# A selective-scan block with a routed expert layer: sigmoid, silu, softplus, 1/sqrt and expert choice rewritten

## The edit

1. Sigmoid and silu become `0.5 * (1 + tanh(x / 2))`: ScalarE writes the tanh out of PSUM, and VectorE forms `(tanh + 1) * product` with the other factor in PSUM. The 0.5 is multiplied into `w_in` and `w_fd` once at the start, on GpSimd. Caps, the Ln and Exp pairs and the GpSimd products go.
2. The softplus's logarithm is one pass over 128x2048 with a table loaded ahead of it and the other one behind it.
3. 1/sqrt is a power of -0.5 on GpSimd.
4. The expert's choice and place are worked out on tiles in the PSUM bank `aB`; two conversions are merged into the operation ahead of them, and the token counter moves to GpSimd.
5. STEPS has new positions. The expert stage is as before.

```diff
-    dve_b_stats=27, dve_b_aggr=31, dve_logits=45, dve_choice=48, dve_slot=52, pool_z=(20, 24),
-    pool_cap=(13, 20), pool_lost=(42, 50), pool_sum=(43, 51), pool_dt=(44, 52), pool_u=(50, 57), ...
+    act_e=(30, 40), act_rounded=(33, 41), act_ln=45, ... dve_z=(5, 9, 13, 16), dve_gate=(38, 44, 47, 50, 53, 57),
+    dve_choice=50, dve_slot=58, pool_lost=(39, 44), pool_sum=(51, 56), pool_dt=(56, 57), pool_u=(56, 63), ...
...
+            logits, probs, best = by_expert(aB, 0), by_expert(aB, 64), by_expert(aB, 128)
+            counts, chosen, places = by_expert(aB, 0), aB[:, NT * NE:NT * NE + NE], by_expert(aB, 128)
+            inv_sm, slot_f, over_f = aB[:, 192:192 + NT], aB[:, 192:192 + NT], aB[:, 256:256 + NT]
...
+                def rsqrt(src, scale, eps, side, moments, moved, done, c):
+                    pool.wait_ge(s[moments], c + 1)
+                    pool.sem_inc(passed_pool, 1)
+                    pool.tensor_scalar(vv[side][:, :], src, scale, eps, ALU.mult, ALU.add).then_inc(s[moved], 1)
+                    pool.wait_ge(s[moved], c + 1)
+                    pool.tensor_tensor(rs[side][:, :], vv[side][:, :], inv_sqrt[:, :], ALU.pow).then_inc(s[done], 1)
...
+                        act.activation(z[q][:, d, :], aB[:, :], ACT.Tanh, scale=0.5).then_inc(s["a_free"], 1)
...
+                    if k == at["act_ln"]:
+                        act.preload_act_table_set(LOG)
+                        act.wait_ge(s["sp_c"], 2 * c + 2)
+                        act.activation(u[q][:, :, :], u[q][:, :, :], ACT.Ln, bias=1.0).then_inc(s["sp_l"], 1)
+                        act.preload_act_table_set(EXP_TANH)
...
+                        dve.wait_ge(s["a_free"], a_count(i, f"gate{d}"))
+                        dve.wait_ge(s["a_ready"], a_count(i, f"in{d}"))
+                        dve.scalar_tensor_tensor(out=z[q][:, d, :], in0=z[q][:, d, :], scalar=1.0, in1=aB[:, :], op0=ALU.add,
+                                                 op1=ALU.mult).then_inc(s["a_free"], 1)
...
-                        act.activation(fe[(f // 2) % 2][0:w, f % 2, :], pB[0][0:w, :], ACT.Exp, scale=-1.0)
-                        act.activation(gu[0:w, f, :], pB[0][0:w, :], ACT.Copy).then_inc(p_free[0], 1)
+                        act.activation(gu[0:w, f, :], pB[0][0:w, :], ACT.Tanh, scale=0.5).then_inc(s["f_tanh"], 1)
...
+                        dve.wait_ge(s["f_tanh"], FB * c + f + 1)
+                        dve.scalar_tensor_tensor(out=gu[0:w, f, :], in0=gu[0:w, f, :], scalar=1.0, in1=pB[0][0:w, :], op0=ALU.add,
+                                                 op1=ALU.mult).then_inc(p_free[0], 1)
...
-                        dve.tensor_tensor(tmp8[:, :, :], pe_[:, :, :], pm[:, :].unsqueeze(2).broadcast_to([P, NT, NE]), ALU.is_ge).then_inc(s["rt_step"], 1)
+                        dve.tensor_tensor(best, probs, pm[:, :].unsqueeze(2).broadcast_to([P, NT, NE]), ALU.is_ge).then_inc(s["rt_step"], 1)
...
-                        dve.tensor_tensor(tmp8[:, :, :], tmp8[:, :, :], rank.unsqueeze(1).broadcast_to([P, NT, NE]), ALU.mult).then_inc(s["rt_step"], 1)
+                        dve.tensor_tensor(best, best, rank.unsqueeze(1).broadcast_to([P, NT, NE]), ALU.mult).then_inc(s["rt_step"], 1)
...
-                        dve.tensor_scalar(token[:, :], token[:, :], float(T), None, ALU.add)
...
-                        dve.tensor_scalar(over[:, :], over[:, :], float(C * (NE + 1)), NOWHERE, ALU.is_ge, ALU.mult).then_inc(s["oh_ready"], 1)
+                        dve.tensor_scalar(over[:, :], over_f, float(C * (NE + 1)), NOWHERE, ALU.is_ge, ALU.mult).then_inc(s["over_ready"], 1)
```

More of the change, by code:

```diff
@@ new lines @@
+    act_row=25, act_xlT=(33, 38), act_probs=49, act_base=50, dve_z=(5, 9, 13, 16), dve_x1=(21, 24), dve_gate=(38, 44, 47, 50, 53, 57),
+    dve_gate_up=(39, 45, 48, 51, 54, 58), dve_row=(12, 19), dve_r_stats=20, dve_r_aggr=20, dve_b_stats=28, dve_b_aggr=34, dve_logits=45,
+    dve_choice=50, dve_slot=58, pool_lost=(39, 44), pool_sum=(51, 56), pool_dt=(56, 57), pool_u=(56, 63), pool_x1x=42, pool_scatter=63,
+    pool_a_rsqrt=24, pool_p_rsqrt=28, pool_r_rsqrt=25, pool_b_rsqrt=50, act_first_fold=5, act_save=3,
@@ L139, in build @@
             work = sb("work", [P, DB, T])
-            sp_log, sp_fix = work[:, 0:2, :], work[:, 2:4, :]
+            lost = [work[:, 2:4, :], work[:, 0:2, :]]
             bc = sb("bc", [2 * NS, T])
@@ L152, in build @@
             x1n = work[:, 0:2, :].rearrange("p a (b d) -> p (a b) d", d=D)
-            fe = [sb(f"fe{i}", [P, 2, T]) for i in range(2)]
             row = sb("row", [P, NT, ROW])
@@ L159, in build @@
             ss = {s: sb(f"ss_{s}", [P, NT]) for s in "ap"}
-            lv = {s: sb(f"lv_{s}", [P, NT]) for s in "aprb"}
-            y0 = {s: sb(f"y0_{s}", [P, NT]) for s in "aprb"}
             vv = {s: sb(f"vv_{s}", [P, NT]) for s in "aprb"}
-            tt = {s: sb(f"tt_{s}", [P, NT]) for s in "aprb"}
+            inv_sqrt = sb("inv_sqrt", [P, NT])
             rs = {s: sb(f"rs_{s}", [P, NT]) for s in "aprb"}
@@ L386, in side @@
                 def side(i, par, n):
-                    if on("norm", i) and n == at["pool_a_newton"]:
-                        newton(ss["a"][:, :], 1.0 / D, RMS_EPS, "a", "a_y0", "a_newton", "a_rs", i + 2)
+                    if on("norm", i) and n == at["pool_a_rsqrt"]:
+                        rsqrt(ss["a"][:, :], 1.0 / D, RMS_EPS, "a", "a_ss", "a_vv", "a_rs", i + 2)
                     if on("route", i):
[L390 to L393, removed]
+                        if n == at["pool_r_rsqrt"]:
+                            rsqrt(mv["r"][:, :, 1], 1.0, LN_EPS, "r", "r_aggr", "r_vv", "r_rs", i - 2)
                             shifts("r", "r_rs", "r_shift", i - 2)
-                        if n == at["pool_b_newton"]:
-                            newton(mv["b"][:, :, 1], 1.0, LN_EPS, "b", "b_y0", "b_newton", "b_rs", i - 2)
+                        if n == at["pool_b_rsqrt"]:
+                            rsqrt(mv["b"][:, :, 1], 1.0, LN_EPS, "b", "b_aggr", "b_vv", "b_rs", i - 2)
                             shifts("b", "b_rs", "b_shift", i - 2)
@@ L429, in side @@
                             pool.tensor_tensor(x1[:, :, :], x1[:, :, :], xp[:, :, :], ALU.add).then_inc(s["x1x_ready"], 1)
[L430 to L438, removed]
+                        if n == at["pool_p_rsqrt"]:
+                            rsqrt(ss["p"][:, :], 1.0 / D, RMS_EPS, "p", "p_ss", "p_vv", "p_rs", c)
                     if on("route", i) and n == at["pool_scatter"]:
                         c = i - 2
-                        pool.wait_ge(s["slot_ready"], c + 1)
+                        pool.wait_ge(s["a_free"], a_count(i, "counts"))
                         pool.sem_inc(passed_pool, 1)
+                        pool.tensor_scalar(token[:, :], token[:, :], float(T), 1.0, ALU.add, ALU.mult).then_inc(s["token_moved"], 1)
                         pool.wait_ge(s["zeroed"], 16 * (S // T))
@@ L447, in side @@
                                                     oob_is_err=False).then_inc(s["scattered"], 16)
+                pool.wait_ge(s["gates_loaded"], 2 * 16)
+                pool.wait_ge(s["started"], 1)
+                pool.tensor_scalar(w_in_s[:, :, :], w_in_s[:, :, :], 0.5, 1.0, ALU.mult, ALU.mult).then_inc(s["in_halved"], 1)
+                pool.wait_ge(s["late_loaded"], 6 * 16)
+                pool.tensor_scalar(w_fd_s[:, 0:FB - 1, :], w_fd_s[:, 0:FB - 1, :], 0.5, 1.0, ALU.mult, ALU.mult)
+                pool.tensor_scalar(w_fd_s[0:FW[-1], FB - 1, :], w_fd_s[0:FW[-1], FB - 1, :], 0.5, 1.0, ALU.mult, ALU.mult).then_inc(s["down_halved"], 1)
                 iterations(pool, iteration)
@@ L456, in _ @@
                 act.wait_ge(s["started"], 1)
-                def start_rsqrt(src, scale, eps, side, ln_done, y0_done, count):
-                    act.activation(lv[side][:, :], src, ACT.Ln, bias=eps[:, 0:1], scale=scale).then_inc(s[ln_done], 1)
-                    act.wait_ge(s[ln_done], count)
-                    act.activation(y0[side][:, :], lv[side][:, :], ACT.Exp, scale=-0.5).then_inc(s[y0_done], 1)
                 def iteration(i, par):
@@ L524, in project @@
                         act.activation(hT[:, j, :], aB[:, :], ACT.Copy, scale=norm1_s[:, j:j + 1]).then_inc(s["a_free"], 1)
[L525 to L529, removed]
-                            act.wait_ge(s["a_ready"], a_count(i, f"gate{d}"))
-                            act.activation(u[q][:, d, :], aB[:, :], ACT.Exp, scale=-1.0).then_inc(s["a_free"], 1)
-                        else:
-                            if on("feed", i) and d == 0:
-                                act.wait_ge(p_free[0], p_count(0, i, "acc2"))
-                                act.wait_ge(p_free[1], p_count(1, i, "acc3"))
-                            act.wait_ge(s["a_ready"], a_count(i, f"in{d}"))
-                            act.activation(z[q][:, d, :], aB[:, :], ACT.Copy).then_inc(s["a_free"], 1)
-                    if k in at["act_sigmoid"]:
```

(121 more changed lines are left out.)

115 lines of the change are left out of this document (37 added, 78 removed).

## The computation

```python
h  = rmsnorm(x); z = (h @ w_in) * sigmoid(h @ w_gate)
dt = softplus(z @ w_dt + dt_b); B, C = split(z @ w_x)
s[t] = exp(dt[t] * A) * s[t-1] + (dt[t] * z[t]) * B[t]        # per channel and state
x1 = x + (sum_n s * C + z * Dp) @ w_out
x2 = x1 + (silu(hn @ w_fg) * (hn @ w_fu)) @ w_fd               # hn = rmsnorm(x1)
xl = layernorm(x + x2)
gates = softmax(xl @ wg); e = argmax(gates)                    # one expert, 1024 places each
out = layernorm(xl + gate * expert_e(xl))                      # an overflowing token keeps layernorm(xl)
```

## Baseline

| What | us |
|---|---|
| median of three runs | 2977.97 |
| profiled execution, its own time | 2978.89 |
| span of its trace | 2977.1 |
| VectorE busy in the span | 2455.5 (82%) |
| TensorE matmuls busy | 2380.6 (80%) |
| GpSimd busy | 2122.8 (71%) |
| ScalarE busy | 1764.3 (59%) |

### Its profile

One profiled execution on the slowest core, in us unless ns is written; L12 is line 12 of the kernel. 1 busy time (PEld: TensorE's weight loads), 2 busy tenths in 40 slices (PEclk: granted clock), 3 DMA queues, 4 the chain that ended last, 5 costly groups with the idle time before them and its releaser, 6 DMA issues. The chain is left out here.

```text
span 2977.1 us, 40009 instructions
## 1 busy us (share of the span) xinstructions
PE 2380.6 (80%) x10912; PEld 1578.3 (53%) x10912; DVE 2455.5 (82%) x3357; ACT 1764.3 (59%) x3211; POOL 2122.8 (71%) x1852
## 2 busy tenths in 40 slices
PE   5668887879796979697969796979797776699997
PEld 1345554545454545454545454545454544588896
DVE  0899899989898989899989998999999982356565
ACT  4557675747575757575757575757565533545452
POOL 2888888888888888878887878797979742123232
PEclk9779897979797979798979797989798888799998
DMA  6211101010101010101011110101111010222220
GB/s 188 75 48 38 43 22 64 23 66 22 64 23 58 30 57 30 57 31 56 31 40 48 30 57 23 65 22 65 43 37 43 29 50 14 95 76 78 94 76 33
DMA packets 84923, 152.22 MB, mean 51 GB/s; under 512 B 8876, under 2 KB 60402, under 8 KB 84672
## 3 DMA queue, kind: packets, MB, share of 16 engines
q1 hardware_dynamic: 78528, 132.83, 13.8%
q0 software_dynamic: 6144, 16.56, 1.6%
HBM read 115.38 MB, written 34.34 MB: 50 GB/s over the span
## 5 line engine op out<-in xcount | busy, mean ns | idle before, releaser
L700 DVE TENSOR_TENSOR_SCAN h<-dA,carry,ub 128x512 f32<-128x512 f32 x1024 | 1296.8, 1271 | 126.7 <-POOL ub L352 91.6
L352 POOL TENSOR_TENSOR ub<-u,b_all 128x512 f32<-128x512 f32 x1024 | 1278.3, 1275 | 50.0 <-DVE h L700 43.4
L472 ACT ACTIVATE dA<-dt,A 128x512 f32<-128x512 f32 x1024 | 693.8, 685 | 581.8 <-DVE h L700 557.0
L830 PE MATMUL hB<-cst,h 128*128 128x128 f32 x4096 | 702.0, 310 | 385.9 <-DVE h L700 263.2
L830 PEld LDWEIGHTS hB<-cst,h 128*128 128x128 f32 x4096 | 536.6, 158 | 723.3 <-issue 405.4
L685 DVE SCALAR_TENSOR_TENSOR acc<-hB,c_tok,acc 128x512 f32<-128x512 f32 x960 | 699.1, 728 | 99.8 <-PE hB L830 93.7
L1239 POOL DMA_INDIRECT out<-y,rows x64 | 73.3, 1145 | 269.1 <-DVE y L1203 254.4
L836 PE MATMUL aB<-z,w_dt_s 128*128 128x512 f32 x512 | 250.2, 613 | 6.8 <-ACT u L555 5.0
L836 PE MATMUL pB<-hnT,w_fu_s 128*128 128x512 f32 (+1 forms) x384 | 208.0, 669 | 3.8 <-DVE gu L734 3.7
L836 PE MATMUL pB<-hnT,w_fg_s 128*128 128x512 f32 (+1 forms) x384 | 209.0, 672 | 1.8 <-ACT hnT L604 1.3
L836 PE MATMUL pB<-w_fd_s,gu 128*128 128x256 f32 (+1 forms) x768 | 201.1, 393 | 8.5 <-POOL gu L362 8.2
(11 more groups left out here) (173 smaller groups left out, 4045.1 us busy)
## 6 DMA issues: line engine op xcount, KB each, us to landing
b_all<-b_scratch SPq DMA_DIRECT2D x128, 512.0 KB, 4.7
b_all<-in_w SPq DMA_DIRECT2D x16, 1024.0 KB, 7.6
slots_dram<-row SPq DMA_DIRECT2D x16, 520.0 KB, 8.1
rows<-slots_dram SPq DMA_DIRECT2D x16, 520.0 KB, 3.7
xa<-in_x SPq DMA_DIRECT2D x16, 512.0 KB, 3.9
xp<-in_x SPq DMA_DIRECT2D x16, 512.0 KB, 6.9
out<-xlT SPq DMA_DIRECT2D x16, 512.0 KB, 3.3
w_dt_s<-in_w_dt SPq DMA_DIRECT2D x1, 1024.0 KB, 7.5
```

What stands on the lines that cost most here:

```text
L352: pool.tensor_tensor(ub[n % 2][:, d, :], u[par][:, d, :], b_all[:, n % 8, :], ALU.mult).then_inc(s["ub_ready"], 1)
L472: act.activation(dA[dA_bank(k)][:, :], dt[par][:, db, :], ACT.Exp, scale=A[:, db, n:n + 1]).then_inc(s["da_ready"], 1)
L700: dve.tensor_tensor_scan(h[n % 2][:, db, :], dA[dA_bank(k)][:, :], ub[n % 2][:, db, :], carry[:, k:k + 1], ALU.mult, ALU.add).then_inc(s[" ...
L830: last = pe.matmul(to[:, k * rows:(k + 1) * rows], tile, ident[0:rows, 0:rows], start=True, stop=True, is_transpose=True)
```

## Measured

Run time went down by 1.1%.

The kernel after takes 2939.76 us, the median of four runs (2937.55 to 2943.53), against 2974.04 us for the kernel before (2967.22 to 2978.08, four runs): a ratio of 0.9888, interval 0.9863 to 0.9913. It is 34 us faster, less than half of the 78 us that were forecast (2978 to 2900 us). The traced execution has a span of 2937.1 us, 40.0 us less than that of before.

What follows compares the result with a forecast made beforehand. The prediction took VectorE to bound the scan stage. A gain of 3.5 us a turn, 56 us over 16 turns, and some 22 us in the first and last turns gave 2900 us, range 2835 to 2975 us.

Steps and rivals of the forecast that it cites:

- VectorE's own work would stay level: VectorE in each turn: ten new products add 7.3 us, the shorter expert choice and merged conversions take off some 7.5 us.
- The small operations wait for GpSimd: Expert choice on VectorE: tiny SBUF operations of 1.14 to 2.27 us seem to wait for GpSimd; 8.7 us become about 1.3.
- The strongest way to a slower kernel: Expert choice: tiny operations stay slow in PSUM, products add 16 times 7.3 less 22, about 3070 us; slower had chance 0.11.
- The step on idle time: Scanning turns: of VectorE's some 12 us idle in a turn of 151, 3.5 us go, 56 us over 16 turns.
- The first reason: Fold's wait for transposes, 6.4 us a turn: a shorter choice frees most of TensorE's 3.4 us standing ahead of them.
- The second: Scanning turns: GpSimd and ScalarE, lighter by some 17 and 15 us a turn, deliver ub and dA earlier.
- The count of turns: Scan stage: the gain of 3.5 us a turn was taken over 16 turns, 56 us.
- The step that failed most: First and last turns, with no scan to hide behind: they lose the caps, Ln and Exp, some 22 us.
- a late `u`: Scanning turns: the late u was counted against the gain, beside a 128x2048 logarithm between two table loads; no separate size.

## Review

### Why the prediction was half right

**The main cause.** The kernel is faster because the expert choice works on PSUM tiles, where its small VectorE operations no longer wait for GpSimd, and it is only 34 us faster because the ten new products a turn on VectorE take most of that gain back and the first scan comes 20 us later. With the choice in PSUM alone (its conversions merged and the token counter on GpSimd) and everything else as before the kernel took 2848.39 us, 128 us less than the 2976.53 us of the kernel before in the same series of runs. Ten idle products a turn put on top of that, which have one factor in PSUM and write a spare tile that nothing reads, brought it to 2934.59 us, 86 us back. With everything changed except that the choice stayed in SBUF it took 2998.49 us, 59 us more than the whole change and 22 us more than the kernel before beside it. The traces give the same account: between the choice alone and the whole change the stretch from the first scan to the last grows by 90.5 us (by 84.6 us with the idle products) and the start by 20.0 us, while the last turns and the expert stage shrink by 13.8 and 4.1 us.

**The forecast that VectorE's own work would stay level was right.** The prediction set 7.3 us for ten products against 7.5 us for the choice. A turn of 64 scans has 139.1 us of VectorE's work before and 138.0 us after. The products take 4 times 0.69 and 6 times 0.67, 6.8 us; the choice alone took 8.3 us off (139.1 to 130.8). Part of that gain went into the copy of the token number, the one operation of the choice still with SBUF operands alone: 0.16 us before, 1.51 us after. With the idle products it took 2.27 us, against 0.47 us without them, so that 1.8 us of the 6.1 us by which they lengthen a turn are this copy and not the products.

**The small operations wait for GpSimd.** The prediction took this from an operation of 2.27 us on 32 elements. It held: in the trace of before, three of them end within 0.03 us of the GpSimd instruction beside them, and the operation of 2.27 us takes 0.19 us in the last scanning turn, where GpSimd idles. In PSUM they take 0.15 to 0.20 us with GpSimd busy. The strongest way to a slower kernel, that they stay slow in PSUM, did not come.

**The step on idle time came near in size, with one of its two reasons wrong.** The prediction took 3.5 us of VectorE's idle time off each turn, because the transposes no longer stand behind the choice and because GpSimd and ScalarE get lighter and deliver earlier. The idle time fell by 2.6 us, from 12.1 to 9.5 us, and VectorE's work by 1.1 us. The first reason held: the wait for the transposes fell from 6.4 to 4.4 us a turn, and to 4.5 us with the choice in PSUM alone. The second brought little: the scan's waits for `ub` of GpSimd and `dA` of ScalarE are 2.4 us a turn, against 3.4 us before and 2.9 us with the idle products and neither engine relieved, while the products for `z` wait 1.9 us a turn for TensorE, a wait that the kernel before doesn't have. A turn took 147.5 us with GpSimd and ScalarE relieved of some 16 and 15 us, and 147.1 us with the idle products and neither relieved. Whether the one-pass logarithm, its table loads or the new positions hide a gain of the relief was not tested.

**The count of turns was too high.** The 3.5 us were multiplied by 16. From the choice of the third turn to that of the sixteenth a turn falls from 150.4 to 147.1 us, 43 us in 13 turns. The first two scanning turns route no tokens, so they carry products and have no choice to shorten: from the first scan to the choice of the third turn it takes 372.4 us instead of 361.4, in part because the choice stands two steps later. From the first scan to the last the gain is 40.8 us, where 56 were forecast.

**The step that failed most is the start and the end.** The prediction let the turns without a scan lose some 22 us, as caps, Ln and Exp fall out of them; instead they take 6.5 us more together. At the end the loss came, 13.3 us between the last scan and the expert stage. At the start the first scan came 19.8 us later, at 104.3 us instead of 84.5. Some 13 us of it are an order of work: GpSimd waits for the last weight to arrive (20.5 us) and halves `w_fd`, used much later, before it does the first 1/sqrt, which all of the first chunk needs and which is done at 23.56 us instead of 10.85. With the halving moved into the first scanning turn the first scan came at 90.6 us. The way from the 1/sqrt to the first dt is 2.5 us shorter. Then some 10 us go in the softplus: the one-pass logarithm is followed by six GpSimd operations of 2.35 us in a row, 14 us, with no scan to cover them. With the logarithm of the first chunk in halves the way from the first dt to the first `ub`, which the first scan needs, was 34.9 us instead of 40.0 (30.2 before). The prediction had put a late `u` against the scanning turns and had not followed GpSimd's order through the start.

**Sum.** In the traces: start +19.8, scans -40.8, last turns -13.3, expert stage -5.7 (unchanged code, which varied from 414 to 423 us over seven kernels), together -40. The forecast had -56 and -22.

What stays open: with the halving moved the first scan comes 13.7 us earlier, but the whole takes 2934.92 us, 5 us less than 2939.76 us. In the traces most of the lead is lost after the third scanning turn, in work that both kernels share; why, and whether it would be lost again, the runs don't show.

### What to carry to other kernels

When an operation on a few elements takes 1 to 2 us on VectorE while GpSimd works, lay both engines' lines side by side; if it ends with GpSimd's instruction, give it a PSUM operand or a place in the turn where GpSimd idles. On a kernel bound by one engine, time the parts of a change apart: here the part that took work off VectorE was worth 128 us, and ten products more a turn on VectorE cost 86 us. Weights that are scaled once on chip belong behind the first work of the engine that scales them, not ahead of it: here that brought the first scan 13.7 us forward, though only 5 us of it showed in the whole.

### What the runs showed of the hardware that was not expected

- The wait moves on to a later operation that has SBUF operands alone. The same copy of 4 elements a partition took 0.16 us where other SBUF operations stood around it, 0.47 us with the choice alone in PSUM, 1.51 us in the kernel after, and 2.27 us with the ten idle products.
- A power of -0.5 on a 128x4 tile takes GpSimd 1.01 to 1.04 us, five times one of the 0.20 us operations of the Newton step that it replaces.
- Of the operations on SBUF tiles beside a busy GpSimd some don't wait: a reduction from 32 to 4 elements took 0.18 us inside a GpSimd instruction of 1.25 us in the kernel before.
- Two switches of ScalarE's table around a logarithm take 1.28 us each in these lines and nothing beside them:

```profile
1048.17 1.28 ACT L524 ACT_TABLE_LOAD   x1
1049.47 1.91 ACT L526 ACTIVATE u<-u 128x2048 f32<-128x2048 f32 x1
1051.39 1.28 ACT L527 ACT_TABLE_LOAD   x1
1052.69 0.69 ACT L437 ACTIVATE dA<-dt,A 128x512 f32<-128x512 f32 x1
```

The Trainium skill's page "ScalarE: Activation LUTs", section "What ACT_TABLE_LOAD costs", has 1283 ns for the load, which these lines show, and 1380 ns of drain beside it, which they do not: the logarithm starts 0.02 us after the load's end, and the load starts within 0.02 us of the end of the instruction ahead of it.
